# Moving the first chunk of the two stages behind an attention into that attention's last group, and the setup into the first stage

**Profile.** One profiled execution on the slowest core, in us unless ns is written; L12 is line 12 of the kernel. 1 busy time (PEld: TensorE's weight loads), 2 busy tenths in 40 slices (PEclk: granted clock), 3 DMA queues, 4 the chain that ended last, 5 costly groups with the idle time before them and its releaser, 6 DMA issues. The chain is left out here.

```text
span 1458.6 us, 37928 instructions
## 1 busy us (share of the span) xinstructions
PE 1317.7 (90%) x12207; PEld 667.6 (46%) x12220; DVE 1112.7 (76%) x2032; ACT 923.0 (63%) x1923; POOL 334.9 (23%) x491
## 2 busy tenths in 40 slices
PE   3888699999999996999997799999999994999998
PEld 2777433333343432555553234343343333666656
DVE  4887799999999971788885999999999922445544
ACT  1111078888888885666653388888888883454553
POOL 3322121212122222344443022222121221100100
PEclk9999789999999998999997699999999995999999
DMA  5221122222222210011102022222322200000000
GB/s 159 63 89 45 51 64 92 66 89 67 87 69 86 69 60 1 14 46 53 41 22 73 23 86 69 87 84 72 92 62 91 80 1 0 9 8 7 14 7 15
DMA packets 60058, 80.75 MB, mean 55 GB/s; under 512 B 18448, under 2 KB 39120, under 8 KB 59856
## 3 DMA queue, kind: packets, MB, share of 16 engines
q1 hardware_dynamic: 59712, 78.97, 17.6%
q10 hardware_dynamic: 144, 0.79, 0.2%
q0 software_dynamic: 128, 0.03, 0.0%
HBM read 30.94 MB, written 14.68 MB: 31 GB/s over the span
## 5 line engine op out<-in xcount | busy, mean ns | idle before, releaser
L720 ACT ACTIVATE a_prob<-banks 128x512 f32<-128x512 f32 (+2 forms) x1152 | 545.4, 543 | 120.0 <-PE banks L839 115.3
L753 DVE TENSOR_REDUCE a_mx<-banks 128x2 f32<-128x1024 f32 (+1 forms) x512 | 559.5, 1150 | 6.8 <-PE banks L823 4.9
L839 PE MATMUL banks<-a_qe,a_ke 64*128 64x512 bf16 (+3 forms) x1536 | 316.0, 329 | 9.9 <-ACT a_prob L720 3.9
L855 PE MATMUL banks<-a_prob,vst 128*32 128x512 f32 (+3 forms) x3072 | 316.4, 498 | 0.3
L688 POOL TENSOR_SCALAR_AFFINE_SELECT a_prob<-a_prob 128x512 f32<-128x512 f32 x256 | 162.6, 636 | 635.1 <-ACT a_prob L720 591.6
L818 PE MATMUL banks<-km,qm 64*128 64x512 bf16 (+3 forms) x1536 | 278.8, 342 | 32.4 <-DVE a_mx L753 12.8
L839 PEld LDWEIGHTS banks<-a_qe,a_ke 64*128 64x128 bf16 x1536 | 106.2, 94 | 176.0 <-ACT a_prob L720 129.6
L818 PEld LDWEIGHTS banks<-km,qm 64*128 64x128 bf16 x1536 | 83.2, 94 | 199.4 <-DVE a_mx L753 107.0
L750 DVE TENSOR_REDUCE a_mx<-banks 128x4 f32<-128x512 f32 (+1 forms) x128 | 119.9, 957 | 15.2 <-PE banks L823 14.6
L823 PEld LDWEIGHTS banks<-ident_bf,late_bf 64*128 64x128 bf16 x2048 | 108.9, 98 | 25.8 <-issue 4.8
L823 PE MATMUL banks<-ident_bf,late_bf 64*128 64x64 bf16 x2048 | 120.4, 194 | 0.0
(11 more groups left out here) (224 smaller groups left out, 1604.4 us busy)
## 6 DMA issues: line engine op xcount, KB each, us to landing
a_qe<-qm SPq DMA_DIRECT2D x32, 512.0 KB, 3.0
a_ke<-km SPq DMA_DIRECT2D x32, 512.0 KB, 3.7
qm<-scratch_q SPq DMA_DIRECT2D x384, 32.0 KB, 2.1
km<-scratch_k SPq DMA_DIRECT2D x384, 32.0 KB, 2.1
scratch_q<-p_parts SPq DMA_DIRECT2D x16, 384.0 KB, 2.9
scratch_k<-p_parts SPq DMA_DIRECT2D x16, 384.0 KB, 2.9
weights<-in_w SPq DMA_DIRECT2D x1, 2162.0 KB, 10.1
x_all<-in_x SPq DMA_DIRECT2D x8, 256.0 KB, 6.0
```

Of the source, the lines that this page charges most:

```text
L720: act.activation(prob[:, k % SLOTS, e, 0:w], c.ps[:, XB + x % XN, 0:w], ACT.Exp, scale=DH ** -0.5).then_inc(x_taken, 1)
L753: dve.tensor_reduce(mx[:, s, :, pairs[0], cl], c.ps[:, bank:bank + 2, 0:w], AX_X, ALU.max).then_inc(s_taken, 1)
L839: ins = pe.matmul(c.ps[:, XB + x % XN, first:first + w], ke[rows, s, at + P * j:at + P * (j + 1)], qe[rows, s, at + q0:at + q0 + w], start ...
L855: ins = pe.matmul(c.ps[32 * hh:32 * hh + 32, OB, q0 - CH * half:q0 - CH * half + w], c.vst[:, s, G * j + hh, :], prob[:, k % SLOTS, hh, 0: ...
```

**Timings so far.**

| what | value |
|---|---|
| time, median of 3 (lowest to highest) | 1460.98 us (1459.49 to 1465.34) |
| the profiled execution's own time | 1460.32 us |
| its span in the profile | 1458.6 us |
| TensorE busy (matmuls) | 1317.7 us, 90% |
| VectorE busy | 1112.7 us, 76% |
| ScalarE busy | 923.0 us, 63% |
| GpSimd busy | 334.9 us, 23% |
| mean granted TensorE clock | 0.959 of full speed |

**Task.**

```python
x  = L0_attn_x                                     # (4, 1024, 128)
xn = layernorm(x)
x  = x + causal_attention(xn, Wq, Wk, Wv) @ Wo.T + bo + moe8(xn)   # softmax gate, threshold 0.1
xn = layernorm(x)
# L1_attn: retention with decay, group norm over (time, head dim) for each head
y  = einsum(q @ k * decay) @ v
yn = (y - y.mean((1, 3))) / sqrt(y.var((1, 3)) + 1e-5)
r  = (yn * gn_weight + gn_bias) @ W_o.T
# L1_ffn: rms norm, attention with normed q and k, then top 2 of 4 experts
h  = rms(xn, n1_w)
a  = xn + mask32(causal_attention(qnorm(h), knorm(h), v(h)) @ wo.T)
f  = a + mask32(moe4(rms(a, n2_w)))
out = x + r + f
```

**Change tried.** Three seams are rewritten. (1) The setup block is gone. Its loads are issued at the head of the first stage, with the first chunk of x first and a semaphore for each kind of data; VectorE clears the two maps and sets the row of minus ones (GpSimd did that) before it takes the statistics of the first chunk, and makes its constants behind them. (2) The first chunk of the stage between is worked off inside the last group of attention 0 by the class `BetweenTail`: digits in the order string say where TensorE's parts stand among X and P. What is left in that stage's `ahead_all` are the copies of q by head, the token products and the first scores. (3) The group-norm block and the first chunk of the last stage go into the last group of attention 1 in the same way (`LastTail`). The scaling of the retention's output, which ScalarE did in the group-norm block, is done by VectorE there. Buffers of the two stages move to rooms that the attention leaves free. The diff, cut:

```diff
-ORDER_LAST = ("SSSXXXXPXSXPPSXSSXSSSXXXSSXPXXSXXSXXXSSPSSXXXPPSSSSXSSXXSSSSXXSSSSSXXSSXSSSPXSXXPXXXSSSPXXXPXSSSSXSX"
-              "XXPSXXSXXS")
+ORDER_LAST = [("SSS0XXXXPXSX1PPSXSSXSSSXXXSSXPXXSXXSXXXSSPSSXXXPPSSSSXSSXXSSSS2XXSSSSSXXSSXSSSPXSX3XPXXXSSSPXXXPXSSS"
+               "SXSXXXPSXXSXXS"),
+              ("SSS0XXXXPXSX1PPS2XSSXSSSXXXSSXPXXSXXSXXXSSPSSXXXPPSSSS3XSSXXSSSSXXSSSSSXXSS4XSSSPXSXXP5XXXSSSPXXXPXS"
+               "SSSXSXXXPSXXSXXS")]
...
-    with nc.sbuf_tensor("minus", [1, 4 * T], BF16) as minus, nc.sbuf_tensor("late", [P, 2 * P], F32) as late, nc.Block() as block:
-        @block.sync
-        def _(sp):
-            sp.dma_start(c.tab[:, :], c.in_tab[:, 0:NTAB]).then_inc(loaded, 16)
-            sp.dma_start(late[:, :], c.in_tab[:, NTAB:NTAB + 2 * P]).then_inc(loaded, 16)
-            sp.dma_start(c.cols[:, :], c.in_cols).then_inc(loaded, 16)
-            for k in range(NCH):
-                src = c.in_x.rearrange("(t p) d -> p t d", p=P)
-                sp.dma_start(c.x_all[:, k * TC:(k + 1) * TC, :], src[:, k * TC:(k + 1) * TC, :]).then_inc(loaded, 16)
-            sp.dma_start(c.w[:, later_w:], c.in_w[:, later_w:]).then_inc(c.later_loaded, 16)
-            sp.wait_ge(loaded, 16 * (4 + NCH))
-        @block.scalar
-        def _(act):
-            act.dma_start(c.w[:, 0:later_w], c.in_w[:, 0:later_w]).then_inc(loaded, 16)
-        @block.vector
-        def _(dve):
-            dve.memset(c.km[:, :, :], 0.0).then_inc(cleared, 1)
-            dve.memset(c.qm[:, :, :], 0.0).then_inc(cleared, 1)
-            dve.wait_ge(loaded, 16 * (4 + NCH))
-            dve.tensor_copy(c.ident_bf[:, :], tab(c, "ident"))
-            dve.tensor_scalar(c.late_bf[:, :], late[:, :], NEG, None, ALU.mult)
-        @block.gpsimd
-        def _(pool):
-            pool.memset(minus[:, :], -1.0).then_inc(cleared, 1)
-            pool.memset(c.neghalf[:, :], -0.5)
-            pool.wait_ge(cleared, 3)
-            for a in range(2):
-                for t in range(2):
-                    r = ROWS * a + 8 * t + TERMS
-                    pool.dma_start(c.km[r:r + 1, :, :], minus[0:1, :].rearrange("p (s n) -> p s n", s=2)).then_inc(rows_set, 16)
-            pool.wait_ge(rows_set, 64)
...
+            def maps():
+                dve.memset(c.km[:, :, :], 0.0).then_inc(maps_cleared, 1)
+                dve.memset(c.qm[:, :, :], 0.0).then_inc(maps_cleared, 1)
+                dve.memset(minus[:, :], -1.0).then_inc(minus_set, 1)
+            def late_half():
+                dve.wait_ge(late_loaded, 16)
+                dve.tensor_scalar(c.late_bf[:, :], late[:, :], NEG, None, ALU.mult)
...
             def ahead_all(i, s):
+                maps()
+                dve.wait_ge(x_loaded[0], 16)
                 statistics(i, s)
+                constants()
                 norm(i, s)
+                late_half()
                 gate_logits(i, s)
...
-            constants()
             ahead_all(0, 0)
+            dve.wait_ge(x_loaded[1], 16)
             behind(0, 0, (0, 1), None)
+            dve.wait_ge(x_loaded[2], 16 * (NCH - 2))
             with dve.Fori(0, NCH // 2 - 1) as i:
...
+            def load_x(k):
+                src = c.in_x.rearrange("(t p) d -> p t d", p=P)
+                sp.dma_start(c.x_all[:, k * TC:(k + 1) * TC, :], src[:, k * TC:(k + 1) * TC, :]).then_inc(x_loaded[min(k, 2)], 16)
+            load_x(0)
+            sp.dma_start(c.tab[:, :], c.in_tab[:, 0:NTAB]).then_inc(tab_loaded, 16)
+            sp.dma_start(c.cols[:, :], c.in_cols).then_inc(cols_loaded, 16)
+            load_x(1)
+            sp.dma_start(late[:, :], c.in_tab[:, NTAB:NTAB + 2 * P]).then_inc(late_loaded, 16)
+            for k in range(2, NCH):
+                load_x(k)
+            sp.dma_start(c.w[:, later_w:], c.in_w[:, later_w:]).then_inc(c.later_loaded, 16)
+            sp.wait_ge(maps_cleared, 2)
+            sp.wait_ge(minus_set, 1)
+            for a in range(2):
+                for t in range(2):
+                    r = ROWS * a + 8 * t + TERMS
+                    sp.dma_start(c.km[r:r + 1, :, :], minus[0:1, :].rearrange("p (s n) -> p s n", s=2)).then_inc(rows_set, 16)
+            sp.wait_ge(rows_set, 64)
...
+class BetweenTail:
+    def gpsimd_inputs(self, pool):
+        c = self.c
+        pool.tensor_copy(self.aos.rearrange("p t (g d) -> p t g d", g=NG), by_group(c.ao_all[:, 0:NG, :, :], 0, TC)).then_inc(self.gathered, 1)
...
+    def gpsimd_late(self, pool):
+        c = self.c
+        pool.wait_ge(self.var_ready, 1)
+        pool.tensor_tensor(c.p3_rstd[:, :], c.p3_var_eps[:, :], c.neghalf[:, 0:TC], ALU.pow).then_inc(self.rstd_ready, 1)
+        pool.wait_ge(self.ms_ready, 1)
+        pool.tensor_tensor(c.p3_r1[:, 0, :], c.p3_ms[:, :], c.neghalf[:, 0:TC], ALU.pow).then_inc(self.r1_ready, 1)
+        pool.wait_ge(self.xn_turned, 1)
+        pool.tensor_copy(c.p3_xn[:, :, :], self.xn).then_inc(self.xn_kept, 1)
...
+    def vector_before_turn(self, dve):
+        c = self.c
+        dve.wait_ge(self.turned, 1)
+        dve.tensor_copy(self.aoT, c.ps[:, 3, :]).then_inc(self.aoT_copied, 1)
+        dve.wait_ge(self.projected, 1)
+        dve.tensor_tensor(c.x_all[:, 0:TC, :], c.ps[:, 2, :].rearrange("p (t d) -> p t d", d=D), c.acc_all[:, 0:TC, :],
+                          ALU.add).then_inc(self.residual, 1)
...
+        dve.wait_ge(self.rstd_ready, 1)
+        for j in range(TC):
+            ins = dve.tensor_scalar(self.xn[:, j, :], c.x_all[:, j, :], c.p3_mv[:, j, 0:1], c.p3_rstd[:, j:j + 1], ALU.subtract, ALU.mult)
+        ins.then_inc(self.normed, 1)
...
+    def vector_behind_turn(self, dve):
+        c = self.c
+        dve.wait_ge(self.xn_turned, 1)
+        dve.tensor_copy(c.p3_xnT[:, 0, :], c.ps[:, 3, :]).then_inc(self.xT_copied, 1)
+        dve.tensor_scalar(c.p3_hT[:, 0, :], c.ps[:, 3, :], col(c, "n1_w"), None, ALU.mult).then_inc(self.xT_copied, 1)
+        for n, g in enumerate(("gq", "gk")):
+            dve.wait_ge(self.made, n + 1)
+            dve.tensor_tensor(c.p3_rqk[:, 0, n, :].rearrange("p (t n) -> p t n", n=P), c.ps[:, 2 + n, :].rearrange("p (t n) -> p t n", n=P),
+                              tab(c, g).unsqueeze(1).to_broadcast([P, TC, P]), ALU.mult).then_inc(self.decayed, 1)
+    def tensor(self, pe, part):
+        c = self.c
+        tile = lambda j: slice(j * P, (j + 1) * P)
+        ident = tab(c, "ident")
+        if part == 0:
+            pe.wait_ge(self.gathered, 1)
+            for j in range(TC):
+                ins = pe.transpose(c.ps[:, 3, tile(j)], self.aos[:, j, :], ident)
+            ins.then_inc(self.turned, 1)
+        elif part == 1:
+            pe.wait_ge(self.aoT_copied, 1)
+            for j in range(TC):
+                ins = pe.matmul(c.ps[:, 2, tile(j)], self.aoT[:, tile(j)], w_of(c, "a0_o"), start=True, stop=True)
+            ins.then_inc(self.projected, 1)
+        elif part == 2:
+            pe.wait_ge(self.normed, 1)
+            for j in range(TC):
+                ins = pe.transpose(c.ps[:, 3, tile(j)], self.xn[:, j, :], ident)
+            ins.then_inc(self.xn_turned, 1)
+        else:
+            pe.wait_ge(c.later_loaded, 16)
+            for n, w in enumerate(("a1_q", "a1_k")):
+                pe.wait_ge(self.xT_copied, 1 + n)
+                pe.matmul(c.ps[:, 2 + n, :], w_of(c, w), c.p3_xnT[:, 0, :], start=True, stop=True).then_inc(self.made, 1)
+    def tensor_banks_free(self, pe):
+        pe.wait_ge(self.decayed, 2)
...
+            def group(n, s, follow=2):
+                masks(n, DIAG[:1])
+                if follow == 0:
+                    tail.gpsimd_early(pool)
+                masks(n, DIAG[1:4])
+                if follow:
                     stage_values(n + 1, 1 - s)
+                if follow == 1:
+                    pool.wait_ge(v_staged, N)
+                    tail.gpsimd_inputs(pool)
+                if follow == 0:
+                    tail.gpsimd_late(pool)
                 masks(n, DIAG[4:])
...
             read_out(N - 1, 1, 1)
+            tail.scalar(act)
...
             ring(ring_uses(N - 2, N // 2 - 1, 0, follow=1))
+            tail.vector_before_turn(dve)
             ring(ring_uses(N - 1, N // 2 - 1, 1, follow=0))
+            dve.wait_ge(x_filled, NX * (N - 1))
+            tail.vector_behind_turn(dve)
             dve.wait_ge(s_taken, 2 + last_turn()[5])
             ring([last_turn()])
...
+                    elif sym in "012345":
+                        if sym == "0":
+                            pe.wait_ge(s_taken, 2 + USES * n + NM)
+                        tail.tensor(pe, int(sym))
...
+            tail.tensor_banks_free(pe)
             ring_part(last_turn(), None)
...
-            for who in done.events:
+            for who, made in (("pe_a", "RK"), ("act_a", "HT"), ("dve_a", "MS"), ("pool_a", "R1")):
+                pool.sem_inc(done[who], at(who, 0, made))
+            for who in ("pe_b", "act_b", "dve_b", "pool_b"):
                 pool.sem_inc(done[who], before(who, 0))
```

(161 more changed lines are left out.)

211 lines of the change are left out of this document (115 added, 96 removed).

**After the run.** The kernel now needs 2.9% less time.

The changed kernel takes 1420.35 us (median of 4, 1417.79 to 1422.23), the kernel before 1463.16 us on the same chips (1459.49 to 1466.04): the ratio is 0.971, with a 95% interval of 0.968 to 0.974, so 38 to 47 us less. The profiled execution has a span of 1418.2 us against 1458.6 us, 40.4 us less.

A forecast was written before the change was run, and what follows sets the result against it. The prediction took the kernel to be bound by latency at three seams, where TensorE idles during short handoffs between engines. Its sum was 1461 - 9 - 17 - 25 + 6 = 1416 us, range 1406 to 1430.

The forecast's parts named there:

- The start: From kernel start to the first transposes: they come near 13.5 us instead of 22.2, 9 us less.
- VectorE's third clear: At the kernel's start: estimated at 1.8 us like the map's, so statistics begin near 7 us.
- the chain from them to the first transposes: At the kernel's start, from statistics to first transposes: 7.5 us before, about 6.5 with some constants overlapped.
- Behind attention 0: From attention 0's end to the next stage's first scores: about 6 us instead of 23, 17 us less.
- The 23 us: Old time from attention 0's end to the first score products, TensorE busy 10.7 us at a granted clock of 0.63.
- the 6 us: New time from attention 0's end to the first scores, with the copies of q and the tokens remaining.
- Behind attention 1: Seam after attention 1: only block entry remains of 29 us, 25 us less.
- the forecast's 29 us: Old time taken for the seam behind attention 1, TensorE busy 9.8 us at a granted clock of 0.56.
- the entry: Block entry behind attention 1, the only part of that seam to remain: 3 to 4 us.
- The cost in the last groups: Both attentions' last groups: moved products take some 5 us each, 3 of them exposed, 6 us given back in all.
- the way to slower: Last groups: TensorE's fixed order waits at every digit, score banks run dry, chains return as stalls; near 1470 us, slower 0.02.
- The room of VectorE: In the attentions' last groups: VectorE, busy about 1 us of 29, has room for its part of the moved work.

**Why the prediction held, and where its terms were off.**

**The main cause.** The change is faster because chains of short handoffs, during which TensorE idled at three seams, now run beside other work. The largest is behind attention 1: from its last output to the first up-projection of the last stage 27.1 us passed, now 0.95 us; with the old group-norm block and first chunk put back it was 26.9 us again. Behind attention 0 the first scores of the next stage come 4.85 us after the attention's end instead of 21.2. At the start the first transposes come at 14.7 instead of 22.2 us. Each undone alone, the seams cost 7.7 us (start, one execution), 10.8 us (behind attention 0) and 16.9 us (behind attention 1, one execution, in which the half clock behind attention 0 cost little: its attention 1 stood 4.3 us earlier than the shorter last group explains). That is 35.4 us, or an estimated 39.7 with the 4.3, of the measured 42.8, whose 95% interval is 38 to 47.

**The sum: 1416 us forecast, 1420.35 measured, inside the range of 1406 to 1430.** 45 us less were forecast, 42.8 us less measured by the medians. The terms as the traces show them are 7.5, 11.8 and 26.2 us gained and 7.2 given back, 38.3 us in all, where the two profiled executions differ by 40.4 us in span. The other 2 us lie in work that was not changed: from the third pair of scores behind attention 0 to the first products of attention 1 the kernel before took 200.5 us and the changed one 198.3, as in the former the half clock fell on that stage's last products (granted clock 0.66 from 780 to 790 us, TensorE 9.2 us busy) and in the latter it did not. With two extra products on TensorE at that stage's start it fell there in the changed code too, so this varies by execution. The nearness of the total owes something to luck, then, as do two of its terms.

**The start, forecast 9 us, was 7.5 us.** The step that failed is the length of VectorE's third clear, put at 1.8 us like that of a map. It took 3.5 us, so the statistics began at 9.4 us and not near 7; the chain from them to the first transposes took 5.3 us and not 6.5, which made good half of the miss. The map's clear goes over 2048 uint32 in 1.76 us; the row of minus ones goes over 4096 bf16 on one partition in 3.47 us, twice the elements in twice the time. The Trainium skill, in VectorE: DVE Perf Modes, section "Zero memsets can be issued as uint32 (trn2)", says that a memset takes a cycle for each element whatever its type, and that a fill of zero can be issued at 4 bytes an element; this trace agrees, 1.76 against 3.47 us. With that row set by GpSimd again, which in the changed kernel idles there for 8.6 us, the first transposes came 2.8 us earlier still, at 11.9 us.

**Behind attention 0, forecast 17 us, was 16.4 us to the first scores but 11.8 us from the third pair on.** The 17 us were 23 less 6. The 23 us are the length of the window around the seam, and from the attention's end to the first scores it was 21.2; the 6 us were 4.85. Both were put 1 to 2 us too long, so that the difference came out near is luck. The step that failed is a term that was left out: the forecast gave nothing for the half clock that had lain over the handoffs and that the stage's first full work would now meet. The granted clock was 0.50 (1.2 GHz) from about 569 to 579 us, and a pair of scores took 2.07 us instead of 1.13. Ahead of that fall TensorE had idled 1.4 us at the block's entry and 2.3 us for the copies of q. With two extra products in the second of these waits the clock stayed at 1.00 and the third pair came 4.6 us earlier, at an unchanged start; with the wait itself shortened it stayed at 1.00 too, each in one profiled execution. The Trainium skill, in TensorE: Matmul & The Clock Gate, section "HAM oscillation — how this bites in real kernels", describes a like case, with waits for DMA: a wait between stretches of products lets the gate throttle the array again, and the next stretch starts at the half rate. These runs agree in kind, with waits for other engines: 0.50 with both waits, 1.00 with the second filled or cut. The loss differs from one execution to the next: all four profiled executions with both waits (the changed kernel, and it with the old start, with the old seam behind attention 1, and with the row of minus ones set by GpSimd) show a fall, but in one it came earlier, was over by the time of the scores, and cost little. Nor is the gain sure to last: in the profiled execution with the extra products the half clock fell on the same stage's last products instead (0.51 from 760 to 770 us, against 1.00 in the changed kernel), and 1.9 of the 4.6 us were left at the start of attention 1. By the medians, whose ranges overlap that of the changed kernel, the extra products gave 3.8 us and the shortened wait 3.1. A loss of this size would be enough for most of the spread of about 4 us among executions of the changed kernel, though that share was not measured.

**A wait that had been hidden came to the surface there.** The copies of q wait for GpSimd to clear the value heads (1.80 us, behind a row of counter settings). Before the change the handoffs covered it; after it, it ends last ahead of the first scores. Moving it behind the copies brought the scores 1.0 us nearer to the attention's end, not the 2.1 expected, because VectorE's copies then ran beside the clear and took 2.57 instead of 1.19 us.

**Behind attention 1, forecast 25 us, was 26.2 us.** The mechanism held: only the block's entry is left. Its sizes did not: the forecast's 29 us are the length of a window, and from the attention's end to the first up-projection it was 27.1; the entry, put at 3 to 4 us, took 0.95. Both were put 2 to 3 us too long, so that the difference came out near is luck. Here the half clock did not grow into a loss for the next work: it was 0.50 from 1194 to 1197 us in the changed kernel and 1.00 from 1200 us on.

**The cost in the last groups, forecast 6 us, was 7.2 us** (3.3 and 3.9). That TensorE's 25 us of 29 left too little room was right: the moved products took it 4.4 us in attention 0 and 5.4 in attention 1, where some 5 were forecast, but 3.3 and 3.9 us of them were exposed and not 3 each. The trace shows the form of it: with the products of the tail in TensorE's fixed order, ScalarE waits up to 1.15 us at a time for scores (ahead of it stand two fp32 products of 512 columns, 1.98 us), and in attention 0 its busy time falls from 24.7 us of the last 29.0 to 21.2 of the last 28.4. The stalls of whole handoffs, the way to slower, did not come: in the trace TensorE sat idle ahead of none of the moved products, so VectorE's and GpSimd's steps were done in time. The room of VectorE was judged rightly (8.4 and 11.6 us busy).

**What to carry to other kernels.**

A stage's first chunk, brought forward through handoffs of a microsecond each, is worth hiding in the last iterations of the stage ahead: the two seams behind the attentions were 21 and 27 us long, with TensorE 10.7 and 9.8 us busy in the windows of 23 and 29 us around them, and hiding them cost 7 us. Measure a seam from event to event and not by the edges of a window. Price it to the point where the pipeline is in its steady state, not to the first instruction, since the half clock can move along onto the work that takes the seam's place, as it did behind attention 0, and look for waits that the old chain had covered. A fill that is not zero, on few partitions, belongs to an engine that is idle: over 4,096 elements of one partition it took 3.47 us on VectorE and 3.50 on GpSimd.

**What was not expected of the hardware.**

The same instructions behind attention 0 met a half clock of some 10 us in three profiled executions and of a few us in a fourth, 4.6 to 4.9 us apart at the third pair of scores. The end of that stage varies too: in three of the eight profiled executions of all these kernels the half clock fell on its last products, and the way from the third pair to the first products of attention 1 took 200.4 to 201.0 us instead of 198.2 to 198.3. And VectorE's copies of 128x512 fp32 out of SBUF took 2.57 instead of 1.19 us for two while GpSimd cleared a buffer in SBUF; they ended 0.3 us after the clear. That is one execution, and what held them up was not tested.
